# Attention and FFN on one core: the third group's keys, the maxima's transfer, and the order around statistics and low parts

## The edit

It has four parts.

- The keys of the third group (g = 2) are projected into `ps_c`, the bank in which the transposed maxima stand, instead of `ps_a`, and ahead of the main loop, in place of 6 of 12 dummy matmuls. ScalarE writes their high part before the loop. The fill of the last eight heads of `k_stack` 2 is cut into two heads after step 0 and six after step 1.
- On VectorE the statistics of group 2 stand between the values' two low parts, and its `norm_apply` ahead of its `keys_low`.
- The rows of maxima go to `q_stack` in one DMA instead of two.
- At the end, `low_probs(61)` stands ahead of the last full `inverse_deviation` on GpSimd, and the transposes of `normed` of group 6 and their copy come after the last `weighted_values` and `attention_out`.

```diff
         def key_bank(g):
-            return ps_c[:] if g < 2 else ps_a[:]
+            return ps_c[:] if g < 3 else ps_a[:]
 # SyncE
-                    sp.wait_ge(k_set[g], (2, 2, 3)[g])
+                    sp.wait_ge(k_set[g], (2, 2, 4)[g])
             def load_max_rows(g):
                 sp.wait_ge(max_rows_ready, g + 1)
-                for t in range(2):
-                    load(q_stack[g % STACKS][ROW_MAX + t:ROW_MAX + t + 1], max_rows[t * H:(t + 1) * H], max_rows_in)
+                load(q_stack[g % STACKS][ROW_MAX:ROW_MAX + 2], max_rows[:], max_rows_in)
 # GpSimd
             for t in range(NC):
                 i, n = t // CH, t % CH
+                if t < NC - 2:
+                    low_probs(t)
                 if t == CH * LG + 5:
                     inverse_deviation(LG - 1, 1)
-                if t < NC - 2:
-                    low_probs(t)
 # ScalarE
             max_rows_out(0)
             values_high(1)
+            keys_high(2)
             for t in range(NC):
...
                 exponentials(t)
                 if t == 0:
-                    fill_keys(2, HP + 4, H)
-                    keys_high(2)
+                    fill_keys(2, HP + 4, HP + 6)
...
                 if group(i + 2) and n == 1:
                     normed_out(i + 2, 0, ps_a)
+                if t == 1:
+                    fill_keys(2, HP + 6, H)
...
-            normed_out(LG - 1, 1, ps_s1[:, 0])
             attention_out(LG, 2)
             attention_out(LG, 3)
             regroup_second_heads(LG)
+            normed_out(LG - 1, 1, ps_s1[:, 0])
 # VectorE
             values_low(0)
-            values_low(1)
             norm_stats(2, 0, range(PAIRS))
             norm_variance(2, 0)
+            values_low(1)
+            norm_apply(2, 0)
             keys_low(2)
-            norm_apply(2, 0)
 # TensorE
             def keys(g):
...
-                if g >= 2:
+                if g == 2:
+                    pe.wait_ge(max_rows_ready, 1)
+                if g >= 3:
                     pe.wait_ge(v_lo_ready, g)
             def transpose_normed(g, n, ps):
...
-                if n == 0 and g >= 2:
+                if n == 0 and g == 2:
+                    pe.wait_ge(v_lo_ready, 2)
+                if n == 0 and g >= 3:
                     pe.wait_ge(k_lo_ready, g + 1)
             def transpose_maxima(g):
                 pe.wait_ge(neg_lo_done, g + 1)
-                if g == 0:
-                    pe.wait_ge(k_lo_ready, 2)
+                if g < 2:
+                    pe.wait_ge(k_lo_ready, g + 2)
...
             values(1)
-            keep_busy(12)
+            keys(2)
+            keep_busy(6)
             for t in range(NC):
                 scores(t)
...
-                if t == 0:
-                    keys(2)
...
-                if t == NC - 1:
-                    pe.wait_ge(max_done, NC)
-                    transpose_normed(LG - 1, 1, ps_s1[:, 0])
             keep_busy(2, ps_s1[:, 1])
             weighted_values(NC - 2)
             keep_busy(2, ps_s1[:, 1])
             weighted_values(NC - 1)
+            pe.wait_ge(max_done, NC)
+            transpose_normed(LG - 1, 1, ps_s1[:, 0])
             for c in range(4):
                 ffn_up(LG - 1, c, up_bank(LG - 1, c))
```

More of the change, by code:

```diff
@@ L415, in max_rows_out @@
                 if g > 0:
-                    act.wait_ge(max_rows_in, 32 * g)
+                    act.wait_ge(max_rows_in, 16 * g)
                 nc.scalar.copy(max_rows[:], ps_c[0:2 * H].bitcast(F16)[:, 0:GT]).then_inc(max_rows_ready, 1)
@@ L857, in scores @@
                 if n == 0:
-                    pe.wait_ge(max_rows_in, 32 * (g + 1))
+                    pe.wait_ge(max_rows_in, 16 * (g + 1))
                 if c >= 2:
```

## The computation

```python
# x, ctx: 64 sequences x 64 tokens x 128; 16 heads of 8 features
q = layernorm(x) @ Wq.T + bq;  k = ctx @ Wk.T + bk;  v = ctx @ Wv.T + bv
attn = softmax(where(mask, -inf, q @ k.T * 8 ** -0.5))        # 64 x 64 per head
x = x + attn @ v
h = relu(layernorm(x) @ w1.T + b1)                            # 512 wide
x = x + f16(f8(h) @ f8(w2).T + f16(b2))                       # rounded to small floats
```

## Baseline

| | before |
|---|---|
| median of 3 runs | 221.99 us |
| the profiled execution's own time | 221.13 us |
| its span | 219.1 us |
| mean granted TensorE clock | 0.899 |
| PE busy | 177.4 us (81%) |
| DVE busy | 166.2 us (76%) |
| ACT busy | 152.7 us (70%) |
| POOL busy | 104.0 us (47%) |

### One profiled run, no edit

The page is one execution under the profiler, slowest core; times in us unless marked ns, Lnnn a source line. Parts: engine busy times, 40 slices in busy tenths (PEclk is TensorE's granted clock), DMA queues, the critical chain, the costliest instruction groups (busy, mean ns, idle before and its releaser), DMA issues.

```text
span 219.1 us, 7963 instructions
## 1 busy us (share of the span) xinstructions
PE 177.4 (81%) x3286; PEld 120.4 (55%) x3286; DVE 166.2 (76%) x404; ACT 152.7 (70%) x269; POOL 104.0 (47%) x106
## 2 busy tenths in 40 slices
PE   6796992989695699969996997899499659859773
PEld 2344451677574376746674666567367446545352
DVE  2798985999399976898998999599956846167420
ACT  3784947367587379779977988797669737953553
POOL 0691006265459434944675586544644554642100
PEclk9999999587879679999999999999959955985999
DMA  6443334132135131503221340224011100210211
GB/s 209 160 134 108 116 95 157 52 112 66 33 96 176 29 82 28 176 18 93 70 88 33 85 140 10 58 78 125 13 23 25 58 19 16 75 27 8 75 48 48
DMA packets 20827, 16.77 MB, mean 77 GB/s; under 512 B 10668, under 2 KB 17720, under 8 KB 20792
## 3 DMA queue, kind: packets, MB, share of 16 engines
q1 hardware_dynamic: 20120, 15.98, 24.8%
q10 hardware_dynamic: 672, 0.28, 0.6%
HBM read 5.11 MB, written 2.10 MB: 33 GB/s over the span
## 4 chain that ended last, share of the span: by engine, by line
PE 42%; DVE 22%; ACT 10%; DMA 9%; issue 7%; SPq 5%; POOL 3%; POOLq 0%; DVEq 0%; ACTq 0%
PE ps_c L894 10%; PE ps_s L865 6%; DVE row_max L577 5%; SPq L216 5%; DMA q_stack<-max_rows 5%; PE ps_pv L884 4%; PE ps_a L824 3%; DVE q_stack L671 3%; PE ps_s L838 3%; DMA attn<-attn_q 3%; DVE normed L563 3%; ACT p_hi L467 2%; PE ps_s L785 2%; POOL rstd L335 2%; PE ps_c L907 2%
## 5 line engine op out<-in xcount | busy, mean ns | idle before, releaser
L356 POOL TENSOR_TENSOR p_lo<-probs,p_hi 128x512 f16<-128x512 f32 x62 | 74.0, 1197 | 65.3 <-ACT p_hi L467 65.2
L464 ACT ACTIVATE probs<-ps_s 128x512 f32<-128x512 f32 x64 | 38.4, 600 | 13.0 <-PE ps_s L865 10.8
L577 DVE TENSOR_REDUCE row_max<-ps_s 128x8 f32<-128x512 f32 x64 | 42.7, 679 | 4.9 <-PE ps_s L838 4.7
L467 ACT ACTIVATE p_hi<-ps_s 128x512 f16<-128x512 f32 x64 | 38.2, 596 | 0.0
L865 PE MATMUL ps_s<-q_stack,k_stack 98*64 98x64 f16 x1024 | 30.8, 208 | 8.0 <-DMA q_stack<-max_rows 8.0
L865 PEld LDWEIGHTS ps_s<-q_stack,k_stack 98*64 98x64 f16 x1024 | 23.4, 120 | 17.7 <-DMA q_stack<-max_rows 11.5
L838 PE MATMUL ps_s<-k_stack,q_stack 96*64 96x64 f16 x1024 | 28.3, 202 | 3.7 <-DMA q_stack<-q_lo 1.9
L894 PE MATMUL ps_c<-normed_t,weights_sb 128*128 128x512 f32 x50 | 29.9, 682 | 1.2 <-ACT normed_t L400 0.6
L884 PE MATMUL ps_pv<-v_hi,p_hi 128*128 128x36 f16 x256 | 27.5, 185 | 2.5 <-POOL p_lo L356 2.5
L884 PEld LDWEIGHTS ps_pv<-v_hi,p_hi 128*128 128x128 f16 x256 | 22.4, 100 | 11.3 <-issue 8.8
L884 PEld LDWEIGHTS ps_pv<-v_lo,p_hi 128*128 128x128 f16 x256 | 21.9, 100 | 9.2 <-issue 9.0
(11 more groups left out here) (117 smaller groups left out, 295.1 us busy)
## 6 DMA issues: line engine op xcount, KB each, us to landing
attn<-attn_q SPq DMA_DIRECT2D x62, 36.0 KB, 2.0
x_all<-in_x SPq DMA_DIRECT2D x8, 256.0 KB, 3.8
ctx_all<-in_ctx_t SPq DMA_DIRECT2D x8, 256.0 KB, 4.4
k_stack<-k_hi SPq DMA_DIRECT2D x16, 128.0 KB
q_stack<-q_hi SPq DMA_DIRECT2D x16, 128.0 KB
out<-x_all SPq DMA_DIRECT2D x7, 256.0 KB, 2.3
k_stack<-k_lo SPq DMA_DIRECT2D x8, 128.0 KB
q_stack<-q_lo SPq DMA_DIRECT2D x8, 128.0 KB
```

What stands on the lines that cost most here:

```text
L356: nc.gpsimd.tensor_tensor(p_lo[:, c % 4], probs[:, c % 2], p_hi[:, c % 4], ALU.subtract).then_inc(p_lo_done, 1)
L464: nc.scalar.activation(probs[:, c % 2], ps_s2[:, c % 2], ACT.Exp, scale=HD ** -0.5).then_inc(p_done, 1)
L467: nc.scalar.activation(p_hi[:, c % 4], ps_s2[:, c % 2], ACT.Exp, scale=HD ** -0.5).then_inc(p_hi_done, 1)
L577: nc.vector.tensor_reduce(row_max[:, n // 2, 8 * (n % 2):8 * (n % 2) + 8], ps_s1[:, n % 2].rearrange("p (h k) -> p h k", h=8), AX_X, ALU.m ...
```

## Expected

The prediction took waits at the rows of maxima, the lead-in and the end as what counts: 221.99 - 2.6 - 2.7 = 216.7 us, with nothing for the end; 8 times in 10 between 213.9 and 219.9 us.

## Measured

Change in run time: +2.3%.

The changed kernel takes 226.79 us, the median of 4 runs (225.72 to 227.49). The kernel before, run beside it and earlier, has a median of 223.28 us. The ratio is 1.023 with a 95% interval of 1.0155 to 1.0306: slower, though whether by more than 2% stays open, where 2.4% faster was forecast.

What follows compares the result with a forecast made beforehand.

Steps and rivals of the forecast that it cites:

- the maxima's single transfer: In five steady groups, from maxima copy to first scores: first issue's 0.60 us leaves the chain; 2.6 us counted of 3.0.
- the lead-in: Before the steady groups: VectorE norms group 2 sooner, transposes start near 34.7 instead of 38.71 us; 2.7 us counted of 4.0.
- the end: Last products: GpSimd's last low part leaves their way, but VectorE's two still follow the norming; no gain counted.
- The written way to the other side: Before the steady groups, busy VectorE swallows the lead-in's gain; later end transposes cost 0.5 us: 219.9 us; within 2%: 0.34.

## Looking back

### Why the prediction was wrong

The forecast was 216.7 us, 2.4% faster, from three terms: 2.6 us off for the maxima's single transfer, 2.7 us off in the lead-in, and nothing at the end. Measured was 226.79 us and a ratio of 1.023. The main cause is the end of the kernel, which the forecast counted as nothing and which costs 3.0 to 3.8 us; the second is the single transfer, which saves nothing.

- **The end, counted as 0: it costs 3.0 to 3.8 us.** With the end's part of the change undone alone, the stretch from the variances of group 6 (the last but one) to the end of the kernel went from 28.42 to 24.63 us and the median was 223.46 us (ratio 1.004, 0.995 to 1.012). The end alone, put into the kernel before, made the stretch 28.59 instead of 25.40 us and the ratio 1.026. The forecast saw that the last low parts still follow the norming on VectorE and that the transposes come later, but priced neither the later start of what follows nor the clock. In the trace, the transposes behind the last products no longer stand between the waits: TensorE stands 3.17 us for VectorE's low part, and 1.73 us for ScalarE's copy, which stands behind two DMA issues of 1.52 us. The granted clock falls to 0.50 (1.2 of 2.4 GHz), and the four FFN matmuls of group 6, on the chain, follow 1.7 to 1.9 us apart; in the old order only the first is at half clock and the others follow 0.86 us apart. With both holes filled by dummy matmuls, all four went at full clock, the first started no earlier, and the stretch took 25.57 us: the half clock costs 2.9 us here. Against the old order in the same kernel, the 3.8 us divide into 1.8 us by which the first FFN matmul starts later (8.18 instead of 6.34 us behind the variances) and 2.0 us behind its start. With the copy alone put ahead of the DMA issues the stretch took 26.22 us. How much of the end is GpSimd's new order and how much the later transposes was not measured.
- **The single transfer, counted as -2.6 us: it saves nothing.** "One transfer takes the first issue's 0.60 us off the chain" took for granted that the larger transfer lands as fast as each of the two. It lands 2.88 to 2.92 us behind its issue, where the second of the pair landed 2.15 us behind an issue 0.64 us later. From the copy of the maxima to the scores it is 3.55 us with one transfer and 3.42 us with two. The traces also tell how the transfers are split, by the steps in which the landing is counted: for each of the pair 16, so 32 in every group, the last 3.4 us behind the copy in the steady groups; for the single one three in every group, one at 1.7 us and the other two at about 3.5 us. The Trainium skill, "DMA: Bandwidth & Descriptors", in its section on why a DMA increments its semaphore by 16, says that a transfer is split over the largest number of engines, up to 16, that divides the slowest dimension of both sides. By that rule, each of the pair, 16 rows to 16 runs of one partition, goes over 16 engines, and the single one, 32 rows to 2 partitions, over 2. The traces agree, by the 16 steps of each of the pair, the two late steps of the single one, and 2.9 against 2.15 us from issue to landing. Nor could all of the five groups (the fourth to the eighth) have paid that the forecast counted: in all traces but the one that it was read from, the sixth group's first scores start 5.4 us behind the copy, about 2 us after its rows have landed, as TensorE is at the keys until then, which start 3.4 instead of 1.7 us behind the copy and take 2.1 instead of 1.1 us.
- **The lead-in, counted as -2.7 us: it is there, 1.7 to 3.5 us from the first to the second copy of the maxima.** The six kernels measured with it took 21.75 to 22.17 us there, the three without it 23.85 to 25.22 us. Counted from the first copy, the transposes of group 2 start 3.8 us earlier, as forecast (4.0 us). From the first to the fourth copy the mean of the six is 64.4 us, that of the three others 66.5 us, so 2.1 us are left of the 2.7 us. The kernel with the lead-in alone shows no gain in its time that the measurement could resolve, ratio 1.001 (0.986 to 1.016).
- **The base of the sum.** The forecast took one trace of the kernel before, with steady groups of 20.18 us, for what the kernel always does. Its sixth group took 24.96 us in a second trace of the same instructions, with the clock at 0.50 instead of 1.00, and the stretch from the fourth to the eighth copy of the maxima 86.31 instead of 81.93 us. The changed kernel's +3.72 us in that stretch, and its +2.78 us ahead of the first copy, where both kernels have the same instructions, are therefore no cost of the change that could be shown. The ratio of 1.023 is about 5 us; the end's 3.0 to 3.8 us, less the 2.1 us of the lead-in, are less than that, and the rest isn't shown to be the change's.

The written way to the other side, that the lead-in's gain is swallowed and the end costs 0.5 us (219.9 us), named the right place at the end but at most a sixth of its size, and kept the transfer's 2.6 us. Left open is why one transfer alone gave a ratio of 1.020 (1.010 to 1.031), which is more than its trace explains; the median of all runs of the kernel before in that session, 226.92 us, is level with its 227.37 us.

### What to carry to other kernels

Before moving work behind a wait, look at what it leaves in the wait: an engine whose clock depends on its activity pays for an empty stretch again in the work behind it, here 2.9 us for two holes of 3.17 and 1.73 us. An engine that issues DMAs holds up its own computation by them: put the copy that TensorE waits for ahead of the issues, which was worth 2.2 us here. Merge two small transfers only after looking at how the merged shapes divide, and take at least two traces of the kernel before, if its clock changes within the loop, before a sum of single microseconds is built on one.

### What the runs showed of the hardware

- Of the two holes at the end, ahead of the last products and ahead of the first FFN matmul, either is enough. With the first filled by dummy matmuls, the clock fell from 1.00 to 0.50 in the second, of 2.70 us; with the second cut to 0.68 us by the earlier copy, the first, of 3.17 us, still left two FFN matmuls at 0.50; with both filled it stayed at 1.00 up to the last FFN matmul of group 6. In the old order a hole of 1.86 us (ahead of the products, in the changed kernel with the end put back) was also followed by 0.50, but only up to the first FFN matmul. The Trainium skill, "TensorE: Matmul & The Clock Gate", in Part 1, says that the throttled state is the default and that activity releases it; the trace agrees, 0.50 behind the holes and 1.00 when they are filled.
- Which holes cost depends on the execution. A hole of 1.12 us ahead of the keys in the sixth group went by at 1.00 in the first trace of the kernel before; in traces where it was 1.94 to 1.99 us, the clock had fallen before the keys, which took 2.08 instead of 1.13 us. The Trainium skill, "TensorE: Matmul & The Clock Gate", in Part 1, says that the ramp at the start of a kernel differs from run to run; here such a difference stood within the loop as well and was worth 4.75 us in one group (24.96 - 20.21).
- The kernel before ranged from 221.03 to 236.35 us in 20 runs on one chip.
- A transfer within SBUF from 32 to 2 partitions is counted as landed in three steps and takes 2.88 to 2.92 us from its issue; each of two from 16 partitions to one is counted in 16 steps, and the second takes 2.15 us.
